# Row scores of a two-tile attention: one full-height product in place of two half-height products side by side

## What was changed

The two score products of a group take all 128 partitions of `qst` and `kdiag` each. Before, the first took partitions 0 to 63 and the second 64 to 127, each for the two heads that lie there. `kdiag` is zero on the partitions that are added.

```diff
-                half = P // 2
                 o = quarters(ROWB + 2 * (g % 2))
                 for i in range(2):
-                    r = slice(half * i, half * i + half)
-                    nc.tensor.matmul(o[:, 2 * i:2 * i + 2, :], qst[r, s, g, :], kdiag[r, g, 2 * i:2 * i + 2, :],
+                    nc.tensor.matmul(o[:, 2 * i:2 * i + 2, :], qst[:, s, g, :], kdiag[:, g, 2 * i:2 * i + 2, :],
                                      start=True, stop=False)
```

## What the kernel has to compute

```python
q = jnp.einsum('bsd,hdk->bhsk', query, Wq) / scale
k = jnp.einsum('bsd,hdk->bhsk', key, Wk) / scale
scores = jnp.einsum('bhsk,bhtk->bhst', q, k)
scores = jnp.where(mask[:, None, :, :] == 0, jnp.float32(-1000000000.0), scores)
attn = jax.nn.softmax(scores, axis=-1)
```

## Baseline

| | us |
|---|---|
| median of 3 runs (58.87, 58.91, 59.05) | 58.91 |
| span of the profiled execution, slowest core (all cores 55.9 to 56.8) | 56.8 |
| TensorE busy (87% of the span) | 49.2 |
| VectorE busy (70%) | 39.7 |
| ScalarE busy (50%) | 28.5 |
| GpSimd busy (43%) | 24.6 |
| row maxima on VectorE, 8 reductions | 6.3 |
| mask products of the row scores, 16 at 299 ns | 3.5 busy |

### Profiler output for the unedited kernel

One profiled execution on the slowest core, in us unless ns is written; L12 is line 12 of the kernel. 1 busy time (PEld: TensorE's weight loads), 2 busy tenths in 40 slices (PEclk: granted clock), 3 DMA queues, 4 the chain that ended last, 5 costly groups with the idle time before them and its releaser, 6 DMA issues.

```text
span 56.8 us, 1466 instructions; the slowest of 8 cores (55.9 to 56.8 us)
## 1 busy us (share of the span) xinstructions
PE 49.2 (87%) x546; PEld 34.9 (61%) x546; DVE 39.7 (70%) x128; ACT 28.5 (50%) x65; POOL 24.6 (43%) x54
## 2 busy tenths in 40 slices
PE   4999989788999999799999999999999696896400
PEld 2338959444645676565799999999988533533000
DVE  2836559798985195652695777598876999878850
ACT  0843578581597388634999574428294214100000
POOL 5955820059888895526244800000660063233100
PEclk9999999999999999999999999999999999999965
DMA  0797999993000000000000000000000000000011
GB/s 0 177 250 140 302 261 300 346 341 138 0 12 0 0 0 0 0 12 0 0 12 0 6 6 0 0 12 0 0 6 0 0 0 0 0 0 0 0 46 46
DMA packets 1591, 3.42 MB, mean 60 GB/s; under 512 B 176, under 2 KB 1200, under 8 KB 1328
## 3 DMA queue, kind: packets, MB, share of 16 engines
q1 hardware_dynamic: 1296, 3.05, 19.2%
q10 hardware_dynamic: 288, 0.28, 1.7%
HBM read 3.20 MB, written 0.13 MB: 59 GB/s over the span
## 4 chain that ended last, share of the span: by engine, by line
PE 69%; DVE 19%; issue 3%; ACT 2%; POOL 1%; DVEq 0%; ACTq 0%
PE ps L1032 13%; PE ps L968 9%; PE ps L1080 8%; PE ps L902 5%; PE ps L828 4%; PE ps L899 3%; PE ps L1014 3%; PE ps L936 3%; PE ps L1016 3%; PE ps L1015 3%; PE ps L941 2%; DVE inv_sum L694 2%; DVE kdiag L644 2%; DVE stats L604 2%; DVE k_st L629 2%
## 5 line engine op out<-in xcount | busy, mean ns | idle before, releaser
L353 POOL TENSOR_TENSOR rstd<-var_e,half_neg 128x1 f32<-128x1 f32 (+1 forms) x7 | 4.1, 583 | 16.3 <-DVE var_e L610 16.3
L1080 PE MATMUL ps<-const-float32-0.0 128*128 128x512 bf16 x28 | 8.9, 459 | 0.8 <-PEq L1155 0.8
L1032 PE MATMUL ps<-w_sb,h_sb 128*128 128x128 f32 x64 | 8.4, 279 | 0.0
L536 ACT ACTIVATE probs<-ps 128x512 f32<-128x512 f32 x10 | 5.6, 596 | 5.1 <-PE ps L941 5.1
L1032 PEld LDWEIGHTS ps<-w_sb,h_sb 128*128 128x128 f32 x64 | 7.6, 192 | 0.2 <-issue 0.2
L675 DVE TENSOR_REDUCE neg_max<-ps 128x4 f16<-128x616 f32 x8 | 6.3, 804 | 1.1 <-PE ps L902 1.0
L742 DVE SCALAR_TENSOR_TENSOR acc<-ps,wx,acc 128x128 f32<-128x128 f32 x14 | 4.9, 350 | 1.8 <-PE ps L1032 1.4
L561 ACT ACTIVATE h_sb<-ps 128x512 f32<-128x512 f32 x8 | 4.6, 589 | 2.2 <-PE ps L1016 2.1
L1014 PE MATMUL ps<-xn_hi,w_hi 128*128 128x128 f16 x32 | 5.7, 219 | 0.0
L1016 PE MATMUL ps<-xn_hi,w_lo 128*128 128x128 f16 x32 | 5.7, 219 | 0.0
L1015 PE MATMUL ps<-xn_lo,w_hi 128*128 128x128 f16 x32 | 5.7, 219 | 0.0
(11 more groups left out here) (179 smaller groups left out, 109.3 us busy)
## 6 DMA issues: line engine op xcount, KB each, us to landing
w_sb<-w SPq DMA_DIRECT2D x2, 1024.0 KB, 10.3
rest_sb<-w_rest SPq DMA_DIRECT2D x1, 263.5 KB, 5.7
ctxw_sb<-w_ctx SPq DMA_DIRECT2D x1, 193.0 KB, 5.0
mask_sb<-mask SPq DMA_DIRECT2D x1, 154.0 KB, 3.9
ctx_wk_sb<-ctx_wk ACTq DMA_DIRECT2D x1, 148.5 KB, 3.2
x_sb<-x SPq DMA_DIRECT2D x1, 128.0 KB, 3.0
first_sb<-w_first ACTq DMA_DIRECT2D x1, 128.0 KB, 4.2
out<-x SPq DMA_DIRECT2D x2, 64.0 KB, 1.5
```

What stands on the lines that cost most here:

```text
L536: nc.scalar.activation(probs[:, s, u, :], bank(SCB + n % 2), ACT.Exp).then_inc(probs_ready, 1)
L1032: last = nc.tensor.matmul(ps[:, DOWNB[v % 2], D * (e % 2):D * (e % 2) + D], h_sb[:, s, 2 * e + c, :], w2_sb[:, 2 * e + c, :], start=(c == ...
L1080: nc.tensor.matmul(bank(idle), zero.broadcast_to([P, P]), zero.broadcast_to([P, 4 * P]), start=True, stop=True)
```

## A guess before measuring

TensorE was taken as the limit from about 10.4 to 21 us. Five groups gain 5 x 0.07 = 0.35 us, the first and last lose about 0.03 us each, net about 0.3 us: 58.6 us, between 58.25 and 58.95.

## Timing with the edit

Run time went down by 0.63%.

| | before | after |
|---|---|---|
| median, us (14 runs each, the runs of before taken again beside those of after) | 59.12 | 58.61 |
| ratio after to before, 95% interval | | 0.9937 (0.9914 to 0.996) |
| first row-score product to first projection, us, core 4 | 13.11 | 12.75 |
| first row-score product to last FP8 product, us, core 4 | 43.19 | 42.85 |
| TensorE busy, us | 49.2 | 48.2 |

A forecast was written before the change was run, and what follows sets the result against it.

The forecast's parts named there:

- TensorE as the limit: From about 10.4 to 21 us TensorE works almost without a gap, so a net saving of about 0.3 us reaches the end.
- Side by side, yet not cheaper: Score products of a group: half-height pair 0.24 us plus 0.10 us entry, 0.34 us, against 0.27 us for two full-height ones.
- The saving per group: Score products of a row-score group: full height in place of the half-height pair saves 0.07 us.
- Five groups: The row-score groups other than the first two and the last: gain 5 x 0.07 = 0.35 us.
- The groups without a gain: First group (after idle wait) and last (after 32-column products) lose about 0.03 us each; second's gain lost waiting for `z_k`.
- The other side: Ahead of the score pair, 0.10 us comes with any fp16 product after the mask's: 59.15 us; slower by over 0.3%: 0.12.

## Looking back

### Why the prediction was right in its mechanism, and where its sizes were off

**The cause.** A group has two score products before and after; what the change took away is their half height. With full-height products TensorE no longer changes the height of its products around each group of row scores, and that, not the work of the products, which grew, is what the kernel saved: 0.36 us from the first row-score product to the first projection on every core, 0.34 us to the last FP8 product, 0.63% of the time. A change to half height (64 partitions) costs 0.09 to 0.10 us and the change back to full height (128 partitions) 0.08 to 0.11 us. One small half-height product of 8 columns put into each group of the changed kernel made a group 0.22 us longer and the stretch to the first projection 14.05 us in place of 12.75; the same product over all 128 partitions made a group 0.04 us longer and the stretch 12.93 us.

The Trainium skill, "TensorEngine Tiling (Array Packing)", "Key Properties", says: "Changing tiling mode (not just tile) drains the TensorE". The traces agree as far as they go: the two changes of height together cost about 0.2 us, and a second half-height pair behind the first costs only its 0.13 us; that the cost is a drain shows in no row.

**TensorE as the limit: right.** The prediction said that TensorE works almost without a gap where the change acts and that a saving reaches the end. From the first row-score product to the first projection TensorE is busy 12.36 of 13.11 us before, and of 0.36 us that this stretch lost, 0.34 us were still there at the last FP8 product.

**Side by side, yet not cheaper: right.** The prediction read 0.10 us as the switch to half height, and most of what the pair saves by running side by side as lost in switching back, within the 0.24 us that the pair holds TensorE. With the half-height pair issued twice the group grew by 0.13 us, so the pair's own work is 0.13 us, 0.13 us less than two full-height products take, and 0.11 us of the 0.24 us is the way back.

**The saving per group: too small.** It said 0.07 us, by 0.10 + 0.24 - 0.27 with rounded terms. Measured, a group went from 0.60 us (13.14 to 13.74) to 0.52 us (13.56 to 14.08): 0.08 us. The one group ahead of the 32-column products saved 0.09 us (from the shifted scores ahead of it to the value products, 14.90 to 15.83 before and 15.26 to 16.10 after). Five groups gave 0.41 us, not 0.35.

**The groups without a gain: right in kind, one too dear, and the wait one step off.** The prediction expected no gain from the first two groups and from the last, 0.03 us lost in each of the first and the last, and the second's gain lost at the wait for ScalarE's `z_k`. With the change made in these three alone the kernel took 0.9996 of the time before (0.9974 to 1.0017). The last group cost 0.03 us, as said. The first two together cost 0.02 us up to the transposes behind `z_k`, where 0.03 us was said. The second group's gain was lost ahead of `z_k`: the product for `z`, from which `z_k` is made, waits for ScalarE's `kz`, before the change already (its weight load sat idle 0.3 us for it):

```profile
11.39 0.39 ACT L526 ACTIVATE kz<-ps,ctxw_sb 128x154 f32<-128x154 f32 x1 [0.67 <-PE ps L866]
11.83 0.53 PE L870 MATMUL ps<-kz,ctxw_sb 128*128 128x154 f32 x2
```

From the first row-score product `kz` starts after 1.03 us before and 1.04 us after the change, `z` after 1.47 and 1.49 us. What feeds `kz` is a product that TensorE issues ahead of the second group, so that group cannot bring `z` forward.

**The other side did not come.** The prediction's way to a slower kernel was that the 0.10 us comes with any fp16 product behind the mask's. After the change, fp16 products of full height follow the mask's within 0.26 us, without it. The trace before spoke against it as well: four full-height fp16 products hold TensorE 0.22 us when a mask product follows (14.47 to 14.69) and 0.32 us when the half-height pair follows (14.90 to 15.22), with no mask product in between. (The prediction let six groups lose 0.03 us each or a little more; by its own account of the groups it would be seven, all but the second, or 0.21 us and 59.12 us. The argument stays the same.)

**The time: met partly by luck.** The forecast 58.6 us is the measured 58.61 us, but two small misses cancel in it. The forecast saving was 0.3 us, the measured one 0.37 us (0.24 to 0.51). The kernel before was taken as 58.91 us; measured again it was 58.98 us by the ratio (58.61 / 0.9937; the median over all runs is 59.12 us). The interval of the time alone would not tell 0.37 us from 0.3. The stretch to the first projection does: it lost 0.36 us where the prediction's terms add up to 0.29, and 0.06 us of that difference is the mis-sized saving of the five groups.

### What to carry to other kernels

Count a packed product by the start-to-start times of its neighbours, not by its columns: here a pair of 64-row products of 308 columns saved 0.13 us of streaming and paid about 0.2 us for the two changes of height around it. By these prices packing pays only if enough packed products follow each other without a full-height one between: two pairs in a row took 0.37 us plus 0.10 us of entry, where four full-height products would take 0.53 us (an estimate from 0.26 to 0.27 us a pair; no run had four in a row). And judge a saving of half a per cent by a stretch that begins behind the loads; the span of the slowest core went from 56.8 to 56.9 us while the kernel became faster.

### What the runs showed of the hardware beyond this

Products of 32 columns (the value products, `128*32` in the profile) seem to pay for the change of shape as those of 64 partitions do: in the changed kernel, 0.33 us pass from the last group of eight 32-column products to the next full-height one (18.63 to 18.96), where eight of them followed by eight more of their kind take 0.22 us (20.59 to 20.81). So some changes of shape of this kind stand in both kernels. No run told the change of shape there from the change of number type, fp32 to fp16, that comes with it.

A full-height product of 8 columns costs about 0.03 us ahead of full-height products (13.47 to 13.50, put into each group of the changed kernel), so little is paid for one more product as such; the height is what is paid for.
